# A gated cross-attention block on eight cores: high/low parts for all feed-forward weights, a residual centred by the matrix engine

## The chip, the cores and the metric

The kernel runs on all eight cores of one Trainium2 chip. Each core takes one of eight batch elements and works alone; no data pass between cores. The metric is the device time of the slowest core in microseconds (us). The engines are called PE (matrix products; PEld is its weight load), DVE (vector), ACT (activations), POOL (general) and SP (issues transfers). Each executes its own program in order; semaphores tie them together.

## The reference

Per batch element, with x of 128 tokens × 256 and a context y of the same shape:

```python
x = x + tanh(g_xattn) * xattn(layernorm(x), y)
x = x + tanh(g_ffn) * ffn(layernorm(x))
```

`xattn` takes the 128 tokens as width: 16 heads of 8 rows each, length 256, logits q·k scaled by 1/sqrt(8), softmax, values from y. `ffn` is a mixture of eight experts of width 176 beside a shared one of width 352, 1760 columns in all: `silu(h @ gate) * (h @ up)`, weighted per token, times `down`. The router takes a softmax over eight logits, keeps the two best of four groups of two, and in them the two best experts, with their scores as weights. Everything is fp32.

## The kernel before

**Attention (lines 567 to 724 on PE).** Queries and keys are split into fp32r high and low parts and placed into `qs` and `ks`. Heads are handled in eight pairs. For each pair p: `scores(p)` on PE, `maxima(p)` on DVE (a reduction over 1024 columns, then a high and a low part of the maximum), `shift(p)` on PE (line 600: adds the maxima to the queries in PSUM, with filler products `busy` that fill PE's time), `shifted_queries(p)` on ACT (line 351, tile `qm`), `less_maxima(p)` on PE (line 614: four products into `STP`, interleaved with the scores of pair p + 3), and `exponentials(p)` on ACT (line 355, tile `probs`, 1024 columns; the last pair in two halves). `values(g, c)` multiplies with the values of a group of four heads, `attention_copy(g)` takes the result to `avsb` (groups 0, 1, 3 on ACT, group 2 on DVE), and `turn(g)` transposes it back. `residual(k)` on DVE (line 442) divides by the sums: part 0 has the tokens 0 to 95, part 1 the tokens 96 to 127, which come from group 3 (heads 12 to 15).

**Between attention and feed-forward.** PE makes the mean over the 256 features of x and of the attention's output (`input_mean`, `mean`, lines 702 to 710). DVE adds (x1T), subtracts the mean into `cT_hi` (fp32r) and `cT`, and makes `cT_lo`. The factor 1/std of the layer norm is applied later, as a scale, so `gate_up` can start from the centred tokens. PE transposes x1, DVE adds x, takes its statistics, POOL raises to the power −1/2 (line 315), and `fhalf`, `fsq`, `shw` follow on DVE.

**Feed-forward.** The columns are cut into five blocks of 352, 480, 416, 256 and 256. `gate_up(j)` (line 726) multiplies block j: for blocks 0 to 2 (`SPLIT = 3`) three fp32r products high×high, high×low, low×high; for blocks 3 and 4 one product in full fp32, which the trace shows as two instructions for each. ACT takes tanh (`gate_tanh`), DVE `gate_block(j)` and `up_block(j)`, PE transposes (`act_turn`), ACT copies the result to `hT` (`act_copy`), and `down(j)` multiplies with `wd` in full fp32 into half of PSUM tile `MR`. The eight router logits are the last columns of block 0's gate; the ranks are small DVE operations between the block work, on SBUF tiles.

**Weights.** SP issues all transfers at the start, the last is `wd`. POOL makes `wgu_hi` and `wgu_lo` of blocks 0 to 2 one after the other (lines 304 to 313), then waits for `f_ve` and does the power. ACT's program between the last exponentials and the feed-forward is this:

```python
            for c in range(TC):
                exponentials(PAIRS - 1, slice(c, c + 1))
            attention_copy(GROUPS - 1)
            ...
            gate_tanh(0)
```

PE's order in the feed-forward is written out by hand: blocks 0, 1, 2, `act_turn(0)`, block 3, `down(0)`, `act_turn(1)`, block 4, `act_turn(2)`, `down(1)`, `act_turn(3)`, `down(2)`, `act_turn(4)`, `down(3)`, `down(4)`.

Of the kernel before, what the change touches and what calls it, by code (L numbers as in the profile page):

```python
# [13 lines left out]
ALU = mybir.AluOpType  # L14
# [32 lines left out]
C_ID, C_L4, C_L8 = 0, 128, 144  # L47
C_ALL = 208
# [32 lines left out]
SPLIT = 3  # L81


def flamingo_kernel(nc, x, y, xT, yT, gates_in_dram, wgu_dram, wd_dram, consts, out):
    with ExitStack() as ctx:
# [6 lines left out]
        def sem(name):  # L92
# [8 lines left out]
        mean_of = sb("mean_of", [128, 128])  # L101
# [18 lines left out]
        qs = sb("qs", [128, GROUPS, L], F32R)  # L120
        qm = sb("qm", [128, GROUPS, L], F32R)
        ks = sb("ks", [128, GROUPS, L], F32R)
# [3 lines left out]
        probs = sb("probs", [128, HEADS, TC, L])  # L126
# [4 lines left out]
        x1T = sb("x1T", [128, TC, W])  # L131
        cT = sb("cT", [128, TC, W])
# [11 lines left out]
        nl = sb("nl", [W, 1])  # L144
# [4 lines left out]
        sc = sb("sc", [W, EXPERTS])  # L149
        gs = sb("gs", [W, 4])  # L150
        cmp4 = sb("cmp4", [W, 4, 2 * 4])
        rk4 = sb("rk4", [W, 4])
        m8 = sb("m8", [W, EXPERTS])
        cmp8 = sb("cmp8", [W, 8, 2 * 8])
        rk8 = sb("rk8", [W, EXPERTS])
        wk = sb("wk", [W, EXPERTS])
# [3 lines left out]
        wgu_hi = sb("wgu_hi", [128, weight_columns(SPLIT, 0)], F32R)  # L160
        wgu_lo = sb("wgu_lo", [128, weight_columns(SPLIT, 0)], F32R)
        wd = sb("wd", [128, NC, L])
        act_ = sb("act_", [W, FPAD])
        th = sb("th", [W, RING, max(BLOCKS)])
        tmp = sb("tmp", [W, RING, max(BLOCKS)])
        hT = sb("hT", [128, NC, W])
        yo = sb("yo", [W, L])
# [10 lines left out]
        w_high = [sem(f"w_high{j}") for j in range(SPLIT)]  # L178
        w_low = [sem(f"w_low{j}") for j in range(SPLIT)]
        c_high, c_low = sem("c_high"), sem("c_low")  # L180
        wd_in, out_done = sem("wd_in"), sem("out_done")
# [14 lines left out]
        a_rec, a_norm, x1T_done, mean_mm, c_done, x1_t, x1_sb = (  # L196
            sem(n) for n in ("a_rec", "a_norm", "x1T_done", "mean_mm", "c_done", "x1_t", "x1_sb"))
# [4 lines left out]
        gu_mm, th_done, tmp_done, act_done, act_t, hT_done, y_mm, y_done = (  # L202
            sem(n) for n in ("gu_mm", "th_done", "tmp_done", "act_done", "act_t", "hT_done", "y_mm", "y_done"))
# [25 lines left out]
        means = (S[1][:, 1, tokens_of[0]], AV[:, 1, tokens_of[1]])  # L229
        x1_bank = MR[:, 0, :]  # L230
# [45 lines left out]
        def _(pool):  # L276
# [6 lines left out]
            def placement(n, parts, sign):  # L283
# [15 lines left out]
            pool.wait_ge(v_in, 16)  # L299
            pool.wait_ge(gates_done, 1)  # L300
            pool.tensor_scalar(vt[:, :, :, 0:CH], vtok[:, :, :].rearrange("p c (h d) -> p c h d", d=CH),
                               tg[:, 0:1], 1.0, ALU.mult, ALU.mult).then_inc(vt_set, 1)

            def split(j, up):
                c = part_columns(j, up)
                pool.tensor_scalar(wgu_hi[:, c], wgu[:, c], 1.0, 1.0, ALU.mult, ALU.mult).then_inc(w_high[j], 1)  # L306
                pool.wait_ge(w_high[j], up + 1)
# [7 lines left out]
            pool.tensor_tensor(frs[:, :], fve[:, :], mhalf[:, :], ALU.pow).then_inc(f_rstd, 1)  # L315

        @block.scalar
        def _(act):
# [62 lines left out]
            def act_copy(j):  # L381
                act.wait_ge(act_t, j + 1)
                c = chunks_of(j)
                act.activation(hT[:, c[0]:c[-1] + 1, :], turned(j)[:, 0:128 * len(c)], ACT.Copy).then_inc(hT_done, 1)  # L384

            gate_tanh(0)
            gate_tanh(1)
            gate_tanh(2)
            act_copy(0)
# [7 lines left out]
        def _(dve):  # L397
            dve.memset(idle[:, :].bitcast(F32), 0.0).then_inc(idle_set, 1)  # L398
            dve.memset(mxs[:, :, :, :].bitcast(F32), 0.0).then_inc(dve_set, 1)
            dve.memset(mean_of[:, :], 1.0 / L).then_inc(dve_set, 1)  # L400
# [41 lines left out]
            def residual(k):  # L442
# [7 lines left out]
                dve.wait_ge(a_norm, k + 1)  # L450
                if k == 0:
                    dve.wait_ge(xT_in, 16)
# [3 lines left out]
            def centre(k, dst, done):  # L456
                tokens = tokens_of[k]
                mean = means[k].unsqueeze(1).to_broadcast([128, TC, tokens.stop - tokens.start])
                dve.wait_ge(mean_mm, k + 1)
                dve.wait_ge(x1T_done, k + 1)  # L460
                dve.tensor_tensor(dst[:, :, tokens], x1T[:, :, tokens], mean, ALU.subtract).then_inc(done, 1)
# [3 lines left out]
            for k in range(2):  # L465
                centre(k, cT_hi, c_high)
            for k in range(2):
                centre(k, cT, c_done)
            dve.wait_ge(c_high, 2)
            dve.wait_ge(c_done, 2)  # L470
            dve.tensor_tensor(cT_lo[:, :, :], cT[:, :, :], cT_hi[:, :, :].bitcast(F32), ALU.subtract).then_inc(c_low, 1)

            dve.wait_ge(x1_t, 1)
            dve.wait_ge(x_in, 16)
            dve.tensor_tensor(x1[:, :], x1_bank, xtok[:, :], ALU.add).then_inc(x1_sb, 1)
            dve.wait_ge(x1_sb, 1)
            dve.bn_stats(fst[:, :], x1[:, :]).then_inc(f_bn, 1)
# [3 lines left out]
            dve.tensor_scalar(fve[:, :], fmv[:, 1:2], EPS, None, ALU.add).then_inc(f_ve, 1)  # L481

            dve.wait_ge(gu_mm, 1)
            dve.tensor_reduce(nl[:, :], gate_bank(0)[:, FS:FS + EXPERTS], AX.X, ALU.max, negate=True).then_inc(nm_done, 1)
            dve.wait_ge(f_rstd, 1)
            dve.wait_ge(nm_done, 1)
            dve.tensor_tensor(nm[:, :], nl[:, :], frs[:, :], ALU.mult).then_inc(nm_done, 1)
            dve.tensor_scalar(fhalf[:, :], frs[:, :], 0.5, None, ALU.mult).then_inc(f_half, 1)
            dve.tensor_tensor(fsq[:, :], frs[:, :], frs[:, :], ALU.mult).then_inc(f_sq, 1)
            dve.wait_ge(f_sq, 1)  # L490
            dve.tensor_scalar(shw[:, :], fsq[:, :], 0.5, None, ALU.mult).then_inc(f_sh, 1)

            def router_scores():
# [3 lines left out]
                dve.tensor_scalar(sc[:, :], e8[:, :], er[:, 0:1], 0.5, ALU.mult, ALU.mult).then_inc(routed, 1)  # L497
                dve.wait_ge(routed, 2)
                dve.tensor_reduce(gs[:, :], sc[:, :].rearrange("p (g e) -> p g e", e=2), AX.X, ALU.max).then_inc(routed, 1)

            def compare(done, v, size, cmp):
                other = v.unsqueeze(1).to_broadcast([128, size, size])
# [5 lines left out]
            def rank(done, size, cmp, lower, rk):  # L508
# [4 lines left out]
                dve.tensor_reduce(rk, cmp[:, :, :], AX.X, ALU.add).then_inc(routed, 1)  # L513

            def keep_groups():
                dve.wait_ge(routed, 7)
                dve.scalar_tensor_tensor(m8[:, :].rearrange("p (g e) -> p g e", e=2),
# [333 lines left out]
```

## Time and profile before

| | us |
|---|---|
| three runs | 54.39, 54.35, 54.29; median 54.35 |
| the profiled execution | 54.48 |
| its span on core 6, the slowest | 52.6 |
| spans of the eight cores | 51.6 to 52.6 |
| PE busy | 46.9 (89%) |
| DVE busy | 29.4 (56%) |
| ACT busy | 22.6 (43%) |
| POOL busy | 21.5 (41%) |

The span runs from the first to the last instruction. Times of rows are counted from its start. A matmul's duration in a row includes its way through the array, and neighbours overlap; the pace is read from starts, or from a piece of the chain of waits, which has a start, a length and the number of instructions in it.

### The profile page before, as it was taken

Reading aid. Unit: us, or ns where it says so; the run is one execution under the profiler, and the core shown is the slowest. Engines: PE = TensorE matmul, PEld = TensorE weight load, DVE = VectorE, ACT = ScalarE, POOL = GpSimd, SP = SyncE. Lnnn points to the kernel's source line nnn. Section 1 sums busy time; section 2 is a strip of 40 time slices with the busy share of each in tenths; the row PEclk is TensorE's granted clock in tenths of the full one; section 3 lists DMA queues with packets and bytes.
Section 4 is the critical chain, followed back from the end, with each engine's and each line's share of the span. In section 5 each row is a group of like instructions: output and inputs, shape, how many; then the busy total and the mean of one; then the engine's idle time right before and its main releaser. Section 6 shows DMA issues by size and latency. Waiting matters only on the chain.

```text
span 52.6 us, 950 instructions; the slowest of 8 cores (51.6 to 52.6 us)
## 1 busy us (share of the span) xinstructions
PE 46.9 (89%) x345; PEld 37.0 (70%) x345; DVE 29.4 (56%) x88; ACT 22.6 (43%) x44; POOL 21.5 (41%) x29
## 2 busy tenths in 40 slices
PE   1999999999999999888999688999999999999900
PEld 1999687789878554552565566988998888888500
DVE  3436403999989999700027378579989957000030
ACT  0764148420977989799530200073244074023000
POOL 5537300399999999999992000400000000000000
DMA  0565999999999999930000000000000000000002
GB/s 0 146 155 89 310 302 303 286 295 299 281 291 350 369 343 338 349 142 0 0 12 0 0 0 6 0 0 0 0 0 0 0 0 0 12 0 0 0 0 100
DMA packets 1876, 6.29 MB, mean 119 GB/s; under 512 B 336, under 2 KB 1104, under 8 KB 1744
## 3 DMA queue, kind: packets, MB, share of 16 engines
q1 hardware_dynamic: 1584, 6.10, 37.7%
q10 hardware_dynamic: 288, 0.13, 1.0%
q8 instruction: 3, 0.05, 0.4%
q14 instruction: 1, 0.01, 0.0%
HBM read 6.10 MB, written 0.13 MB: 118 GB/s over the span
## 4 chain that ended last, share of the span: by engine, by line
PE 77%; ACT 11%; DVE 4%; issue 2%; DVEq 0%
PE S L746 15%; PE S L571 12%; PE MR L771 12%; ACT probs L357 8%; PE AV L571 8%; PE STP L632 5%; PE STP L746 4%; PE MR L605 3%; PE S L597 3%; PE S L663 2%; PE MR L654 2%; PE AV L654 2%; PE STP L761 2%; ACT avsb L349 2%; PE MR L610 2%
## 5 line engine op out<-in xcount | busy, mean ns | idle before, releaser
L308 POOL TENSOR_TENSOR wgu_lo<-wgu,wgu_hi 128x960 fp32r<-128x960 f32 (+3 forms) x6 | 11.8, 1974 | 0.5
L426 DVE TENSOR_REDUCE S<-S 128x4 f32<-128x1024 f32 x8 | 9.8, 1228 | 0.9 <-PE S L597 0.7
L357 ACT ACTIVATE probs<-STP 128x1024 f32<-128x1024 f32 (+1 forms) x9 | 8.3, 931 | 1.4 <-PE STP L632 1.2
L571 PE MATMUL S<-idle 128*128 128x256 f32 x27 | 6.3, 409 | 1.2 <-DVE idle L398 1.2
L771 PE MATMUL MR<-wd,hT 128*128 128x256 f32 (+1 forms) x28 | 6.7, 379 | 0.0
L571 PEld LDWEIGHTS S<-idle 128*128 128x128 f32 x27 | 5.6, 309 | 1.5 <-DVE idle L398 1.2
L771 PEld LDWEIGHTS MR<-wd,hT 128*128 128x128 f32 (+1 forms) x28 | 5.0, 190 | 0.6
L306 POOL TENSOR_SCALAR wgu_hi<-wgu 128x960 fp32r<-128x960 f32 (+3 forms) x6 | 5.4, 893 | 0.0
L632 PE MATMUL STP<-qm,ks 32*128 32x256 f32 x32 | 4.0, 323 | 0.8 <-ACT probs L357 0.6
L571 PE MATMUL AV<-idle 128*128 128x256 f32 x30 | 4.7, 289 | 0.0
L353 ACT ACTIVATE qm<-MR 64x256 fp32r<-64x256 f32 x8 | 3.0, 378 | 3.6 <-PE MR L610 3.6
L571 PEld LDWEIGHTS AV<-idle 128*128 128x128 f32 x30 | 4.0, 189 | 0.3
L597 PE MATMUL S<-ks,qs 32*128 32x256 f32 x32 | 4.0, 328 | 0.0
L654 PE MATMUL AV<-probs,vt 128*32 128x256 f32 x48 | 3.8, 391 | 0.0
L746 PE MATMUL S<-wgu,cT 128*128 128x256 f32 x16 | 3.8, 379 | 0.0
L632 PEld LDWEIGHTS STP<-qm,ks 32*128 32x128 f32 x32 | 2.5, 182 | 1.7 <-issue 1.5
L565 DVE SCALAR_TENSOR_TENSOR yo<-MR,tg,x 128x256 f32<-128x256 f32 x1 | 0.5, 484 | 5.3 <-PE MR L771 5.3
L384 ACT ACTIVATE hT<-STP 128x384 f32<-128x384 f32 (+1 forms) x3 | 1.6, 526 | 3.6 <-PE STP L761 3.6
L746 PEld LDWEIGHTS S<-wgu,cT 128*128 128x128 f32 x16 | 2.9, 190 | 0.3
L605 PEld LDWEIGHTS MR<-qs,identr 128*128 128x128 f32 x8 | 1.5, 186 | 2.3 <-issue 1.2
L605 PE MATMUL MR<-qs,identr 128*128 128x256 f32 x8 | 3.0, 372 | 0.1
L315 POOL TENSOR_TENSOR frs<-fve,mhalf 128x1 f32<-128x1 f32 x1 | 0.6, 556 | 5.7 <-DVE fve L481 5.7
(132 smaller groups left out, 82.1 us busy)
## 6 DMA issues: line engine op xcount, KB each, us to landing
wd<-wd_dram SPq DMA_DIRECT2D x1, 1792.0 KB, 18.9
wgu<-wgu_dram SPq DMA_DIRECT2D x2, 512.0 KB, 14.3
wgu<-wgu_dram SPq DMA_DIRECT2D x1, 960.0 KB, 9.6
wgu<-wgu_dram SPq DMA_DIRECT2D x1, 832.0 KB, 11.8
wgu<-wgu_dram SPq DMA_DIRECT2D x1, 712.0 KB, 6.7
xn<-x_dram SPq DMA_DIRECT2D x1, 144.5 KB, 2.7
yn<-y_dram ACTq DMA_DIRECT2D x1, 128.0 KB, 2.8
vtok<-yT_dram SPq DMA_DIRECT2D x1, 128.0 KB, 5.3
```

The lines of the kernel that those rows point to most:

```text
L306: pool.tensor_scalar(wgu_hi[:, c], wgu[:, c], 1.0, 1.0, ALU.mult, ALU.mult).then_inc(w_high[j], 1)
L308: pool.tensor_tensor(wgu_lo[:, c], wgu[:, c], wgu_hi[:, c].bitcast(F32), ALU.subtract).then_inc(w_low[j], 1)
L353: act.activation(qm[pair_rows(p), p // 2, :], shifted[pair_rows(p), :], ACT.Copy).then_inc(m_done, 1)
L357: act.activation(probs[:, 2 * p:2 * p + 2, c, :], STP[:, :, c, :], ACT.Exp).then_inc(exp_done, 1)
L426: dve.tensor_reduce(maxima_of(p), S[p % 2][:, :, :].rearrange("p h (c s) -> p (h c) s", s=L), AX.X, ALU.max, negate=True).then_inc(s_max, 1)
L571: pe.matmul(bank, idle[:, 0:128], idle[:, :], start=True, stop=True)
L597: return pe.matmul(S[p % 2][:, n, L * c:L * c + L], qs[r, g, 128 * c:128 * c + 128], ks[r, g, :], start=True, stop=True)
L605: pe.matmul(shifted, identr[:, :], qs[:, p // 2, :], start=True, stop=False)
L632: mm = pe.matmul(ST[n][:, c, :], ks[r, p // 2, 128 * c:128 * c + 128], qm[r, p // 2, :], start=True, stop=True)
L654: mm = pe.matmul(av_bank(g)[32 * i:32 * i + 32, :], vt[:, c, h, :], probs[:, h, c, :], start=(c == 0), stop=(c == TC - 1))
L746: mm = pe.matmul((up_bank if up else gate_bank)(j)[:, 0:width], tokens[:, c, :], w[:, c, :], start=(n == c == 0), stop=(n == len(parts) - ...
L771: mm = pe.matmul(y_bank, hT[0:K, c, :], wd[0:K, c, :], start=(c == 0), stop=(c == NC - 1))
```

## The change

- POOL makes high and low parts of all five blocks; only block 4's high part is made by ACT. `vt` moves between the two halves of block 0's split.
- `wd` gets high parts (ACT, four pieces of 4, 3, 3 and 4 chunks of 256 columns) and low parts (POOL, the same pieces, after the power). `down` is three fp32r products; its tokens get a high part (ACT, formerly `hT`) and a low part (DVE, `low_parts`).
- The centring is a product with I − 1/L for the own half and −1/L for the other, over x and over the attention's output, accumulated in PSUM. x1 is accumulated in PSUM as x · I plus the turned attention. DVE only splits the centred tokens.
- `fhalf`, `fsq` and `shw` are computed by POOL.
- The router's small tiles lie in PSUM (`MR`, first half), two of them in both memories.
- PE's order: `less_maxima(0)` right behind `scores(2)`, then `shift(1)`, `scores(3)`, `shift(2)`; fewer fillers; `centre(0, xTsb)` behind `turn(0)`; `turn(1)` behind the loop; `act_turn(0)` in the middle of block 2. On ACT `exponentials(0)` comes ahead of `shifted_queries(1)`.
- `wd_hi`, `wd_lo`, `th` and `tmp` take the place of `probs`, `qs`, `qm`, `ks` in SBUF.

```diff
@@ POOL
-            for j in range(SPLIT):
+            for j in range(NB):
                 pool.wait_ge(w_in[j], 16)
                 for up in range(2):
-                    split(j, up)
+                    if j < HIGH_ON_POOL:
+                        high(j, up)
+                    low(j, up)
...
             pool.wait_ge(f_ve, 1)
             pool.tensor_tensor(frs[:, :], fve[:, :], mhalf[:, :], ALU.pow).then_inc(f_rstd, 1)
+            pool.wait_ge(f_rstd, 1)
+            pool.tensor_scalar(fhalf[:, :], frs[:, :], 0.5, 1.0, ALU.mult, ALU.mult).then_inc(f_half, 1)
...
+            pool.wait_ge(wd_in, 16)
+            for n, c in enumerate(WD_PIECES):
+                pool.wait_ge(wd_high, n + 1)
+                pool.tensor_tensor(wd_lo[:, c, :], wd[:, c, :], wd_hi[:, c, :].bitcast(F32),
+                                   ALU.subtract).then_inc(wd_low, 1)
@@ ACT
             shifted_queries(0)
-            for p in range(PAIRS - 1):
+            exponentials(0)
+            shifted_queries(1)
+            for p in range(1, PAIRS - 1):
                 shifted_queries(p + 1)
                 exponentials(p)
...
             for c in range(TC):
                 exponentials(PAIRS - 1, slice(c, c + 1))
+            act.wait_ge(w_in[NB - 1], 16)
+            for up in range(2):
+                c = part_columns(NB - 1, up)
+                act.activation(wgu_hi[:, c], wgu[:, c], ACT.Copy).then_inc(w_high[NB - 1], 1)
+            act.wait_ge(wd_in, 16)
+            for c in WD_PIECES:
+                act.activation(wd_hi[:, c, :], wd[:, c, :], ACT.Copy).then_inc(wd_high, 1)
+
             attention_copy(GROUPS - 1)
@@ DVE
-                dve.tensor_tensor(x1T[:, :, tokens_of[k]], aT[:, :, tokens_of[k]], xTsb[:, :, tokens_of[k]],
-                                  ALU.add).then_inc(x1T_done, 1)
...
+            def high_part(k):
+                dve.wait_ge(c_mm, k + 1)
+                dve.tensor_copy(cT_hi[:, :, tokens_of[k]], centred[k]).then_inc(c_high, 1)
+
+            def low_part(k):
+                dve.wait_ge(c_high, k + 1)
+                dve.tensor_tensor(cT_lo[:, :, tokens_of[k]], centred[k], cT_hi[:, :, tokens_of[k]].bitcast(F32),
+                                  ALU.subtract).then_inc(c_low, 1)
...
             for k in range(2):
-                centre(k, cT_hi, c_high)
...
+                high_part(k)
+                low_part(k)
...
             for j in range(2, NB):
                 gate_block(j)
                 up_block(j)
+                low_parts(j - 1)
+            low_parts(NB - 1)
@@ PE
             scores(2)
-            busy(4, AV[:, 1, :])
+            less_maxima(0)
             shift(1)
-            for p in range(PAIRS):
+            scores(3)
+            shift(2)
+
+            def centre(k, v, first):
+                tokens = tokens_of[k]
+                for c in range(TC):
+                    for n in range(TC):
+                        mm = pe.matmul(centred[k][:, c, :], centre_own if n == c else centre_other[:, :], v[:, n, tokens],
+                                       start=(first and c == n == 0), stop=(not first and c == n == TC - 1))
+                return mm
+
+            for p in range(1, PAIRS):
                 less_maxima(p)
                 if p >= 2:
                     values((p - 2) // TC, p % TC)
-                if p == PAIRS - 1:
-                    turn(1)
                 if p + 2 < PAIRS:
                     shift(p + 2)
                 if p == PAIRS - 2:
                     turn(0)
...
+                    centre(0, xTsb, True)
+            turn(1)
+
             values(GROUPS - 1, 0)
             turn(2).then_inc(av_t, 1)
-            input_mean(1)
             values(GROUPS - 1, 1)
+            centre(1, xTsb, True)
+            pe.wait_ge(x_in, 16)
+            pe.matmul(x1_bank, ident, xtok, start=True, stop=False)
             turn(GROUPS - 1).then_inc(av_t, 1)
-            mean(0)
-            mean(1)
+            for k in range(2):
+                pe.wait_ge(a_norm, k + 1)
+                centre(k, aT, False).then_inc(c_mm, 1)
             for c in range(TC):
-                mm = pe.transpose(x1_bank[:, 128 * c:128 * c + 128], aT[:, c, :], ident)
-            mm.then_inc(x1_t, 1)
+                mm = pe.matmul(x1_bank[:, 128 * c:128 * c + 128], aT[:, c, :], ident, start=False, stop=(c == TC - 1))
+            mm.then_inc(x1_mm, 1)
...
             def down(j):
-                pe.wait_ge(hT_done, j + 1)
+                pe.wait_ge(h_high, j + 1)
                 if j == 0:
-                    pe.wait_ge(x1_sb, 1)
-                    pe.wait_ge(wd_in, 16)
...
+                    pe.wait_ge(w8_done, 1)
+                chunks = chunks_of(j)
+                pe.wait_ge(wd_low, sum(c.start <= chunks[-1] for c in WD_PIECES))
+                for n, (tokens, weights) in enumerate(((hT_hi, wd_hi), (hT_hi, wd_lo), (hT_lo, wd_hi))):
+                    if n == 2:
+                        pe.wait_ge(h_low, j + 1)
```

## Rows read from the trace of the kernel before

**Rows 1.** All cores: span and granted clock of the slowest.
```profile
core 6: 52.6 us, clock 1.000
```

**Rows 2.** Chain of waits: start (us), length (us), engine, tile, line, instructions.
```profile
1.17 4.42 PE S L571 x19
...
14.03 0.71 PE AV L571 x6
...
25.11 0.50 PE STP L632 x4
...
26.55 0.42 PE S L704 x4
...
27.91 0.37 PE AV L704 x4
...
32.42 4.18 PE S L746 x20
36.60 2.29 PE STP L746 x12
...
44.20 1.73 PE MR L771 x8
...
49.97 0.48 DVE yo L565
```

**Rows 3.** Timeline of ACT, 22 to 34: start, us, operation, [idle before, releaser].
```profile
25.65 1.09 ACT L357 ACTIVATE probs<-STP 128x512 f32<-128x512 f32 x2 [0.68 <-PE STP L632]
28.91 0.38 ACT L349 ACTIVATE avsb<-MR 128x256 f32<-128x256 f32 x1 [2.17 <-PE MR L654]
```

**Rows 4.** ACT's groups, shapes apart: | busy us, mean ns | idle.
```profile
L357 ACT ACTIVATE probs<-STP 128x1024 f32<-128x1024 f32 x7 | 7.2, 1026 | 0.8 <-PE STP L632 0.6
...
L357 ACT ACTIVATE probs<-STP 128x512 f32<-128x512 f32 x2 | 1.1, 596 | 0.7 <-PE STP L632 0.7
...
L324 ACT ACTIVATE yh<-yn 128x256 fp32r<-128x256 f32 x1 | 0.4, 417 | 0.5 <-DMA yn<-y_dram 0.5
```

**Rows 5.** Timeline of all engines at the opening of the attention.
```profile
11.35 0.38 ACT L353 ACTIVATE qm<-MR 64x256 fp32r<-64x256 f32 x1 [1.52 <-PE MR L610]
...
13.22 0.38 ACT L353 ACTIVATE qm<-MR 64x256 fp32r<-64x256 f32 x1 [1.49 <-PE MR L610]
...
13.65 0.39 PE L605 MATMUL MR<-qs,identr 128*128 128x256 f32 x1
13.65 1.03 ACT L357 ACTIVATE probs<-STP 128x1024 f32<-128x1024 f32 x1
```

**Rows 6.** Stage after 24.5: PE, PEld, DVE, ACT, POOL busy, clock, DMA share, GB/s.
```profile
24.50:50.00 25.50, 24.22 (x148) 19.57 (x148) 13.46 (x53) 7.35 (x16) 3.93 (x4) 1.00 0.01 2
```

**Rows 7.** Timeline of PE, 23 to 33.
```profile
24.39 0.44 PE L663 MATMUL S<-cst,avsb 128*128 128x128 f32 x2
...
29.35 0.44 PE L663 MATMUL S<-cst,avsb 128*128 128x128 f32 x2 [0.50 <-ACT avsb L349]
...
31.34 0.56 PE L746 MATMUL S<-wgu_hi,cT_hi 128*128 128x360 f32 x2
```

**Rows 8.** Timeline of DVE between attention and feed-forward.
```profile
32.28 0.42 DVE L475 TENSOR_TENSOR x<-MR,xn 128x256 f32<-128x256 f32 x1
...
34.97 0.16 DVE L495 RECIPROCAL er<-es 128x1 f32<-128x1 f32 x1 [0.26 <-ACT e L373]
...
39.26 0.96 DVE L544 SCALAR_TENSOR_TENSOR act_<-tmp,w,S 128x176 f32<-128x176 f32 x3
```

**Rows 9.** Timeline of POOL, 24 to 36.
```profile
26.00 1.96 POOL L308 TENSOR_TENSOR wgu_lo<-wgu,wgu_hi 128x832 fp32r<-128x832 f32 x1
```

**Rows 10.** POOL's groups, shapes apart.
```profile
L308 POOL TENSOR_TENSOR wgu_lo<-wgu,wgu_hi 128x960 fp32r<-128x960 f32 x2 | 4.5, 2244 | 0.2
...
L306 POOL TENSOR_SCALAR wgu_hi<-wgu 128x960 fp32r<-128x960 f32 x2 | 2.0, 1007 | 0.0
```

**Rows 11.** The fillers' line L571: durations in ns, min/median/max, first and last start.
```profile
L571 PEld LDWEIGHTS S<-idle x27: 186/330/338, 1.2 to 8.1; 128*128 128x128 f32 x27
```

More of the change, by code:

```diff
@@ L177, in flamingo_kernel @@
         w_in = [sem(f"w_in{j}") for j in range(NB)]
-        w_high = [sem(f"w_high{j}") for j in range(SPLIT)]
-        w_low = [sem(f"w_low{j}") for j in range(SPLIT)]
+        w_high = [sem(f"w_high{j}") for j in range(NB)]
+        w_low = [sem(f"w_low{j}") for j in range(NB)]
         c_high, c_low = sem("c_high"), sem("c_low")
+        wd_high, wd_low = sem("wd_high"), sem("wd_low")
         wd_in, out_done = sem("wd_in"), sem("out_done")
@@ L383, in act_copy @@
                 c = chunks_of(j)
[L384 removed]
+                act.activation(hT_hi[:, c[0]:c[-1] + 1, :], turned(j)[:, 0:128 * len(c)], ACT.Copy).then_inc(h_high, 1)
             gate_tanh(0)
             gate_tanh(1)
+            act_copy(0)
             gate_tanh(2)
[L389 removed]
             gate_tanh(3)
@@ L465, in _ @@
             for k in range(2):
-                centre(k, cT_hi, c_high)
[L467 to L477, printed above, removed]
+                high_part(k)
+                low_part(k)
+            dve.wait_ge(x1_mm, 1)
+            dve.bn_stats(fst[:, :], x1_bank).then_inc(f_bn, 1)
             dve.wait_ge(f_bn, 1)
@@ L481, in _ @@
             dve.tensor_scalar(fve[:, :], fmv[:, 1:2], EPS, None, ALU.add).then_inc(f_ve, 1)
+            dve.tensor_copy(x1[:, :], x1_bank).then_inc(x1_sb, 1)
             dve.wait_ge(gu_mm, 1)
-            dve.tensor_reduce(nl[:, :], gate_bank(0)[:, FS:FS + EXPERTS], AX.X, ALU.max, negate=True).then_inc(nm_done, 1)
+            dve.tensor_reduce(nl, gate_bank(0)[:, FS:FS + EXPERTS], AX.X, ALU.max, negate=True).then_inc(nm_done, 1)
             dve.wait_ge(f_rstd, 1)
             dve.wait_ge(nm_done, 1)
[L487 to L491, printed above, removed]
+            dve.tensor_tensor(nm[:, :], nl, frs[:, :], ALU.mult).then_inc(nm_done, 1)
             def router_scores():
@@ L614, in less_maxima @@
             def less_maxima(p):
-                ahead = p + 3
+                ahead = p + 3 if p else PAIRS
                 pe.wait_ge(m_done, p + 1)
@@ L734, in gate_up @@
                         pe.wait_ge(act_done if up else tmp_done, j - RING + 1)
-                    if j < SPLIT:
-                        pe.wait_ge(w_low[j], up + 1)
-                        parts = ((cT_hi, wgu_hi), (cT_hi, wgu_lo), (cT_lo, wgu_hi))
-                    else:
-                        parts = ((cT, wgu),)
+                    pe.wait_ge(w_low[j], up + 1)
                     width = BLOCKS[j] if up else gate_width(j)
-                    for n, (tokens, weights) in enumerate(parts):
+                    for n, (tokens, weights) in enumerate(((cT_hi, wgu_hi), (cT_hi, wgu_lo), (cT_lo, wgu_hi))):
                         if n == 2 and j == 0 and up == 0:
-                            pe.wait_ge(c_low, 1)
+                            pe.wait_ge(c_low, 2)
                         w = weights[:, part_columns(j, up)].rearrange("p (c n) -> p c n", n=width)
@@ L746, in gate_up @@
                             mm = pe.matmul((up_bank if up else gate_bank)(j)[:, 0:width], tokens[:, c, :], w[:, c, :],
-                                           start=(n == c == 0), stop=(n == len(parts) - 1 and c == TC - 1))
+                                           start=(n == c == 0), stop=(n == 2 and c == TC - 1))
                     mm.then_inc(gu_mm, 1)
+                    if j == 2 and not up:
+                        act_turn(0)
             def act_turn(j):
@@ L776, in _ @@
                 gate_up(j)
-            act_turn(0)
             gate_up(3)
```

155 lines of the change are left out of this document (78 added, 77 removed).

## The prediction

> **What bounds the kernel now.** I read four views, in this order. All cores: core 6 is the slowest, its span is 52.6 us [rows 1], and that execution took 54.48 us, so 1.88 us lie around the span. It stands 0.13 us above the median of 54.35; my sum is made against 54.48, and 0.13 is taken off at the end. Then the chain of waits: from 32.42 us it is nothing but PE until DVE's last operation at 49.97 [rows 2], so the feed-forward part is bound by PE's instruction stream. Third, the timeline of ACT: its last exponentials end at 26.74 (25.65 + 1.09), it idles 2.17 us, and at 28.91 copies `avsb` of group 3 [rows 3]. PE stands still for that copy: 0.50 us before `turn(3)` [rows 7]. ACT's idle time looks free, but it ends in an instruction on the path. Last, the opening of the attention, for what sets the start of each exponential [rows 5].
>
> **Attention's start.** Before, `less_maxima(0)` came behind `shift(1)` and its fillers, and exp(0) at 13.65. After, it waits only for `qm` of pair 0, ready at 11.35 + 0.38 = 11.73 [rows 5]; four products take 0.50 [rows 2], so exp(0) starts near 12.33, 1.3 us earlier. But exp(0) now stands ahead of `shifted_queries(1)` in ACT's queue: it ends at 13.36 (1.03 long [rows 4]) and `qm` of pair 1 at 13.76, which ended at 13.60 before (13.22 + 0.38). PE's `shift(2)` waits for exactly that; it began at 13.65 [rows 5] and will at 13.80. Behind it come the same fillers and products, so the 1.3 us are given back at once and exp(1) is **0.16 later** (other bound: 0). The later pairs repeat the old loop.
>
> **Attention's end on PE.** `centre(0, xTsb)` is eight instructions of 96 columns; four such took 0.42 in the chain [rows 2], so 0.84. They stand behind `turn(0)` (24.39 [rows 7] + 0.37) and ahead of `less_maxima(7)`, which began at 25.11 [rows 2] and now does at 25.60: the last exponentials come 0.49 later, by both terms 0.65, and end at 27.39. PE's own stretch from there to the end of `values(3, 1)` was 3.74 (to 28.85) and loses the two `input_mean` pieces of 0.42 and 0.37 [rows 2]: it ends at 25.76 + 2.95 = 28.71. For itself the new order would start `avsb` 0.14 to 0.16 earlier.
>
> **ACT's copies, the largest term.** Between the last exponentials and `attention_copy(3)` ACT's program now holds six Copy activations: two of 512 columns (`wgu_hi` of block 4), then 1024, 768, 768 and 1024 (`wd_hi`), 4608 columns. Queued behind them are the `avsb` copy and, waiting for it, `turn(3)`, `residual(1)`, `centre(1)` and `gate_up(0)`, which needs both token parts. 1024 columns took 1.026, 512 took 0.596, a copy of 256 from SBUF to fp32r 0.417 [rows 4]; the first two give 0.84 ns per column. As whole durations: 2 × 0.60 + 2 × 1.03 + 2 × 0.81 = 4.88. Back to back they overlap: two of 512 took 1.09 [rows 3], so the second added 0.49, and 2 × 0.49 + 2 × 0.92 + 2 × 0.71 = 4.24. An SBUF source cost 0.04 more than PSUM (0.417 against the 0.38 of `avsb`): 4.48. I take 4.5, as the six follow one another without a wait; 4.2 and 4.9 are the ends. The weights are there: hardly a transfer is under way after 24.5 [rows 6]. So `avsb` starts at 27.39 + 4.5 = 31.89, not 28.91: **+2.98**, the attention's terms included.
>
> The Trainium skill, ScalarE: Activation LUTs, "What ACT_TABLE_LOAD costs", has 186 ns + 0.833 ns per element and 93 ns of overlap between neighbours. By it the six come to about 4.4 us, an estimate; the rows' slope agrees.
>
> **From `avsb` to the first gate product.** Before, 28.91 to 31.34 = 2.43 [rows 3, 7]. After: `turn(3)` 0.44 behind `avsb`'s start, 0.37 for it, sixteen instructions of `centre(0, aT)` and `centre(1, aT)` at 0.11 = 1.76, four of x1 against `ident` 0.44; together 3.01, **+0.58**. DVE's `rec` and `aT` lie beside `centre(0, aT)`, and `high_part(1)` beside the x1 products. If these cover poorly, +0.2 more.
>
> **The feed-forward part**, from the first gate product to the last `down`, was 49.94 (0.03 ahead of DVE's last operation [rows 2]) − 31.34 [rows 7] = 18.60.
> - Twelve fp32r instructions of 416 columns took 2.29, 0.191 each [rows 2]; 352 columns at 2.4 GHz are 0.027 less, 0.165. The `cT_lo` products began 1.08 behind the first (32.42), and four instructions ahead of them need 0.66: a stall of 0.42 that goes, since `low_part(1)` is done by then. **−0.42**.
> - Blocks 3 and 4: 16 instructions of fp32 at 0.216 (eight of `down`, the same shape, took 1.73 [rows 2]) become 24 of fp32r with 256 columns. Six fillers of that form took 0.71, 0.118 each [rows 2]; continued from 0.191 it would be 0.124. I take 0.118, the row of the same shape: 3.46 − 2.83, **−0.63**.
> - `down`: 28 at 0.216 become 42 at 0.118: 6.05 − 4.96, **−1.09**. At 0.124 both together give 0.40 less.
> - DVE counted from the first gate product: the router's reciprocal was at +3.63 (34.97 [rows 8]) and comes at about +2.5, as x1's add (0.42 [rows 8]) leaves the path, `bn_stats` reads PSUM, and `fhalf`, `fsq`, `shw` go to POOL. 0.33 of doubled small operations and 0.42 of `low_parts(0)` are added before `up_block(1)`, which lands at +7.4; it was +7.9 (39.26). `act_turn(1)`, due on PE at +9.3, finds it done: 0. If reads from PSUM cost DVE 0.05 each it is still in time; without that cover, up to +0.4. The other `low_parts` (0.42 to 0.69) stand beside `down`; the last, 0.55, beside six products worth 0.71.
> - Added waits of PE: `w8_done` ahead of `down(0)`, with `act_turn(1)` queued behind it, set at +7.0 and due at +8.6; `x1_sb` ahead of block 2, set at +1.4, due at +4.6. `act_turn(0)` inside block 2 issues the same two transposes. All 0.
>
> Together **−2.14**.
>
> **POOL.** Per column 1.05 ns for a high half and 2.34 for a low one (1.01 and 2.24 us at 960 [rows 10]). Blocks 0 to 2 ended at 27.96 [rows 9] and end near 27.5 with `vt` moved in between; block 3 adds 3.8, block 4's low half 2.6, so 34. `f_ve` comes near 35.8, so the `pow` queued behind is not held. The four `wd_lo` pieces, 8.4 us, run from 37 to 45.5; `down(3)` needs the last at about 49.5: 4 us of cover. The 64 KB more of constants land ahead of their first critical use: 0.
>
> **Sum.** 2.98 + 0.58 − 2.14 = +1.42; 54.48 + 1.42 − 0.13 = 55.77, so **55.8**. Its own range, from the bounds −0.3/+0.4 (ACT), −0.16/0 (start), +0.2, +0.4 (0.124), +0.4 (DVE), not all at once: 55.3 to 56.7.
>
> **Rivals.**
> 1. *PE's clock falls in the new gap.* PE would be idle from about 29.9 to 32.3, 2.4 us, against 0.50 before. For it: the fillers' weight loads took 330 ns at the start and 186 later [rows 11], the levels of 1.2 and 2.4 GHz (the granted clock reads 1.000 throughout, so the pace is the sign), so a fall can cost half the pace. Against: no gap of this trace shows one. The first stretch, 19 fillers in 4.42 [rows 2], ran at 0.233 each, not 0.118; a stretch like it loses 2.2 us, with 1.5 to 3 as ends: 57.3 to 58.8, **58.0**. The Trainium skill, TensorE: Matmul & The Clock Gate, "HAM oscillation — how this bites in real kernels", warns of idle gaps of this kind; no row here shows it. Chance 0.10.
> 2. *The router waits behind POOL's long subtractions.* `er` goes from SBUF to SBUF while POOL works on the first `wd_lo` piece of 2.4 us. Held until that ends it is 2 us late, and `act_turn(1)` 1.6: **57.4**. In the old trace POOL's last long piece ended at 27.96 [rows 9], so it is silent on this. The Trainium skill, SBUF — State Buffer, "SBUF: two separate sides", lets DVE and GpSimd exclude each other for a whole instruction, but only for certain operands; the router's pairs have one in PSUM now. Chance 0.08.
> 3. *Faster: the copies fit into the gap.* With 1.3 us for all six, `avsb` starts at 28.75: 54.48 − 0.16 + 0.58 − 2.14 − 0.13 = **52.6**. The point that decides is 3.1 us for the six: below it the loss is under the 1.56 gained. Against it: that is 0.67 ns per column where the rows have 0.84. Chance 0.05.
> 4. *The fp32r products bring no pace*, because weight loads or DVE bind: 1.72 lost, **57.5**. For it: DVE has 2.6 us more to do here. Against it: the fillers' 0.118. Chance 0.07.
>
> **How the numbers follow.** The forecast has 0.70. The range 54.9 to 57.5 takes in rivals 2 and 4 and leaves out the clock and the fast case. Faster by over 0.2% (0.11 us, about what a measurement of this kernel can tell from no change): rival 3 and a little for several good bounds at once, 0.06. Within 0.2%: 0.03. Slower: 0.91.
>
> **What would show it.** Right: ACT without a gap from 27.4 to 31.9 and `avsb` directly behind `wd_hi`; PE idle over 2 us until it; exp(0) near 12.3 but exp(1) near 15.5; `less_maxima(7)` near 25.7; `down` at 0.12 per instruction. Wrong: copies at under 0.7 ns per column; filler weight loads of 330 ns, or their like, behind the gap; idle time of DVE ended by POOL; PE waiting for `wd_low`.

## The result, and the profile after

| | before | changed |
|---|---|---|
| executions, us | 54.29 to 54.39 | 60.58, 61.35, 61.43, 66.72 |
| median | 54.37 | 61.39 |
| profiled execution, its span | 54.48, 52.6 | 60.58, 58.4 |
| spans of the eight cores | 51.6 to 52.6 | 54.9 to 58.4 |

The changed kernel is slower: ratio 1.122 (1.109 to 1.134). No ratio in this document counts an execution in which one die ran over 1% longer than the other at a lower clock, or which took over 1.5% more than the fastest of its kernel; here these are 61.43 and 66.72 us. The direction was forecast; the size was not: 55.8 was said, 57.5 was the upper end.

The reason stands in the strips of the page. Changed kernel, core 1, 40 slices of 1.46 us, busy share and granted clock of PE in tenths:

```profile
PE   1999999995999998999996099999999999999910
...
PEclk9999999998559999999999985555799999999999
```

The clock falls twice, near 14.2 us and near 34.7 us, the first time in the slice in which PE had little to do (the 5), the second time in the slice behind the one in which it had nothing (the 0). Before, it was 1.000 on every core [rows 1]. The same in stretches of core 1 (length, then busy PE, PEld, DVE, ACT, POOL, then the granted clock, DMA share, GB/s):

```profile
13.00:14.00 1.00, 0.40 (x5) 0.20 (x4) 0.93 (x4) 0.79 (x2) 0.92 (x2) 1.00 1.03 336
14.00:15.00 1.00, 1.00 (x6) 1.00 (x7) 1.00 (x1) 0.00 (x0) 1.00 (x2) 0.61 0.95 315
...
17.00:18.00 1.00, 1.00 (x9) 1.00 (x7) 0.97 (x2) 0.57 (x1) 1.00 (x1) 0.69 1.15 373
...
32.00:33.00 1.00, 0.00 (x0) 0.00 (x0) 0.00 (x0) 1.00 (x2) 1.00 (x2) 1.00 0.00 0
34.00:35.00 1.00, 1.00 (x10) 1.00 (x10) 0.52 (x3) 0.00 (x0) 0.00 (x0) 0.85 0.00 0
35.00:36.00 1.00, 1.00 (x6) 1.00 (x6) 0.63 (x2) 0.00 (x0) 0.00 (x0) 0.50 0.00 0
...
40.00:41.00 1.00, 1.00 (x5) 1.00 (x5) 0.58 (x4) 0.76 (x3) 1.00 (x1) 0.50 0.00 0
```

On this core each fall lands when PE is already busy again: nothing to do at 32, and the full level until 34.7. 0.50 is the level of 1.2 GHz, 1.00 that of 2.4 GHz. The cores differ (view of all cores, changed kernel): only cores 1 and 6 have the first fall, and all eight have the second. They also begin the attention at different times: `shift(0)` starts at 8.86 to 9.76 us on the six that keep their clock in the opening, and at 9.94 and 10.11 on the two that lose it. So a time of one core is held against that of another by its distance from `shift(0)`.

```profile
core 1: 58.4 us, clock 0.912
...
core 4: 54.9 us, clock 0.969
...
core 6: 58.3 us, clock 0.911
```

What opens the second gap is ACT's queue. Timeline of ACT, changed kernel, core 1; it answers to [rows 3]:

```profile
27.74 1.08 ACT L377 ACTIVATE probs<-STP 128x512 f32<-128x512 f32 x2 [1.20 <-PE STP L664]
28.71 1.15 ACT L392 ACTIVATE wgu_hi<-wgu 128x512 fp32r<-128x512 f32 x2
29.75 3.46 ACT L395 ACTIVATE wd_hi<-wd 128x1024 fp32r<-128x1024 f32 x4
33.12 0.38 ACT L369 ACTIVATE avsb<-MR 128x256 f32<-128x256 f32 x1
```

The idle 2.17 us have been filled, with 4.41 us of copies, and PE pays. Timeline of PE, changed kernel (the bracket is its idle time, 0.50 in [rows 7]); the first row is its last work ahead of the gap:

```profile
30.99 0.68 PE L753 MATMUL STP<-xn,cst 128*128 128x256 f32 x2
33.55 0.44 PE L695 MATMUL S<-cst,avsb 128*128 128x128 f32 x2 [1.88 <-ACT avsb L369]
```

The chain of waits of the changed kernel, core 1, answers to [rows 2]; it now runs through ACT's copies, and the pieces of PE that lie in a fall are longer:

```profile
14.26 1.21 PE AV L603 x6
...
27.27 0.45 PE STP L664 x3
...
28.83 1.03 ACT wgu_hi L392 x2
29.86 3.35 ACT wd_hi L395 x4
33.22 0.28 ACT avsb L369
...
37.49 6.44 PE S L777 x24
...
50.76 1.44 PE MR L808 x12
...
55.78 0.48 DVE yo L597
```

Six fillers took 0.71 before [rows 2] and take 1.21 here; `down`, behind both falls, runs at 0.12 per instruction (1.44 for 12) as forecast.

### The profile page after: what moved, and what is told of

It is laid out like the page before. It is cut to its first block, busy times and chain, and to the rows that moved or that the text cites. A ratio compares the mean times of both kernels' runs of the same rounds, so it can differ in the third digit from the quotient of the medians.

```text
span 58.4 us, 1038 instructions; the slowest of 8 cores (54.9 to 58.4 us)
## 1 busy us (share of the span) xinstructions
PE 51.5 (88%) x379; PEld 43.0 (74%) x379; DVE 31.0 (53%) x89; ACT 26.9 (46%) x50; POOL 36.3 (62%) x42
## 4 chain that ended last, share of the span: by engine, by line
PE 74%; ACT 19%; issue 1%; DVE 1%
PE S L777 16%; PE S L603 11%; ACT probs L377 9%; PE MR L808 9%; PE STP L664 6%; PE AV L603 6%; ACT wd_hi L395 6%; PE STP L777 4%; PE S L730 3%; PE AV L730 3%; PE MR L637 3%; PE S L629 2%; PE AV L686 2%; PE STP L794 2%; ACT wgu_hi L392 2%; PE STP L759 2%
## 5 line engine op out<-in xcount | busy, mean ns | idle before, releaser
L311 POOL TENSOR_TENSOR wgu_lo<-wgu,wgu_hi 128x512 fp32r<-128x512 f32 (+4 forms) x10 | 16.8, 1690 | 0.7
L334 POOL TENSOR_TENSOR wd_lo<-wd,wd_hi 128x1024 fp32r<-128x1024 f32 (+1 forms) x4 | 8.3, 2118 | 0.0
L306 POOL TENSOR_SCALAR wgu_hi<-wgu 128x960 fp32r<-128x960 f32 (+4 forms) x8 | 6.6, 823 | 2.7 <-DMA wgu<-wgu_dram 2.7
L777 PE MATMUL S<-wgu_hi,cT_hi 128*128 128x256 f32 (+3 forms) x16 | 4.9, 397 | 0.0
L777 PE MATMUL S<-wgu_hi,cT_lo 128*128 128x256 f32 (+3 forms) x16 | 4.4, 361 | 0.0
L777 PE MATMUL S<-wgu_lo,cT_hi 128*128 128x256 f32 (+3 forms) x16 | 4.4, 360 | 0.0
L603 PE MATMUL AV<-idle 128*128 128x256 f32 x22 | 4.2, 338 | 0.0
L408 ACT ACTIVATE th<-S,fhalf 128x256 f32<-128x256 f32 (+2 forms) x4 | 2.2, 540 | 3.0 <-PE S L777 2.9
L777 PEld LDWEIGHTS S<-wgu_hi,cT_hi 128*128 128x128 f32 x16 | 3.5, 242 | 0.1
```

The costliest lines, as they stand in the source:

```text
L334: pool.tensor_tensor(wd_lo[:, c, :], wd[:, c, :], wd_hi[:, c, :].bitcast(F32), ALU.subtract).then_inc(wd_low, 1)
L603: pe.matmul(bank, idle[:, 0:128], idle[:, :], start=True, stop=True)
L777: mm = pe.matmul((up_bank if up else gate_bank)(j)[:, 0:width], tokens[:, c, :], w[:, c, :], start=(n == c == 0), stop=(n == 2 and c == TC ...
```

## The experiments

Each is an edit of the changed kernel or of the kernel before, timed beside the kernel before on the same chip (its median 54.38 to 54.49 in all). Theory Q was by then: the copies hold up `avsb` by 3 us, and the gap that this tears into PE's work costs the clock besides.

### Changed kernel, copies behind `avsb`

```diff
-            <six copies>
             attention_copy(GROUPS - 1)
+            <six copies>
```

> The changed kernel with ACT's six copies moved behind the avsb copy of group 3; nothing else. Theory Q (queue and clock together): the copies delay avsb by 3 us, and the 2 us of idle PE that follow are what lets its clock fall near 34 us. Then avsb starts near 28.8 on a core whose opening is undisturbed, PE's gap is about 0.5 us, no half clock behind 30 us, and the time is 53.0 to 54.8 (the upper end if the opening's fall of the clock stays on a core). Rival R (the fall near 34 has nothing to do with the gap, but with the long stretch of work): half clock for about 3 to 6 us remains in the feed-forward part, 56 or more. The fall near 14.7 us on single cores must stay, as the opening is untouched.

Measured: 54.97 us in the profiled execution, spans 51.7 to 52.8, no core under 0.995; the other three 56.48 to 57.12. The second fall is gone, so rival R is out. The slower executions left no rows, only a mean clock for each core: one or two cores stand at 0.937 to 0.969, the others at 0.998 or above. That the opening's fall makes them slower fits but is not shown by this run. Even the best one is above the expected 54.8. The timeline of POOL tells why:

```profile
31.54 3.78 POOL L311 TENSOR_TENSOR wgu_lo<-wgu,wgu_hi 128x512 fp32r<-128x512 f32 x3
35.28 0.55 POOL L325 TENSOR_TENSOR frs<-fve,mhalf 128x1 f32<-128x1 f32 x1
```

The power of the layer norm has no idle time ahead of it: it stands behind three low parts, and the chain of waits of this run goes over it into the router. In the changed kernel POOL waited 4.93 us for `f_ve` at this place, so this queue was hidden only because everything else was late. The opening is untouched here: PE waits 0.60 us for `qm` ahead of `shift(2)` on all eight cores, as it does in the changed kernel, and none of the eight falls in this profile. So the wait alone does not bring the fall.

### Changed kernel, the gap on PE filled

```diff
             pe.matmul(x1_bank, ident, xtok, start=True, stop=False)
+            busy(16, ST[1][:, 0, :])
```

> The changed kernel with 16 filler products (1.9 us at 0.12) on PE behind x1's first product, where PE waits for avsb; ACT's queue as it is. Theory Q: the clock stays at its full level from 30 us on, avsb is still about 3 us late, the feed-forward part takes 16.5 us from the first gate product: 55.8 where the opening is undisturbed, up to 57.5 on a core with the opening's fall. Rival R: the half clock behind 34 us stays and the time is 60 or more.

Measured: 55.72 us in the profiled execution, in which no core fell at either place; the others 57.38 to 58.60. The slower ones have one to six cores at 0.939 to 0.967, so what the 16 useless products are worth is read better from the next two runs, where the opening is filled in both. The profiled execution is the change as it was costed in the prediction. Chain of waits, core 2:

```profile
29.78 1.91 PE STP L603 x16
31.69 0.40 PE S L695 x2
...
34.33 4.63 PE S L778 x24
...
48.83 1.94 PE MR L809 x15
50.77 0.02 issue
```

### Changed kernel, the opening filled

```diff
             scores(2)
+            busy(2, AV[:, 1, :])
             less_maxima(0)
...
             scores(3)
+            busy(5, AV[:, 1, :])
             shift(2)
```

> The changed kernel with fillers in the opening of the attention alone: two ahead of less_maxima(0), five behind scores(3). Theory Q: no core shows a half clock between 13 and 18 us; the later fall stays on all cores; spans of all cores like those of the undisturbed ones, 55 to 56.5, time 57.5 to 58.5. Rival: the opening's fall comes from something else than PE's idle 0.6 us near 13.3 us (the load of eight cores at once), and some cores still show it: 60 or more.

Measured: 59.03 us median (58.87 to 59.65), ratio 1.084 (1.076 to 1.091). In its profile all eight cores stand at 1.00 from 12 to 18 us, three of them with `shift(0)` at 10.02 to 10.11, as late as on the two that fell in the changed kernel; all eight have the late fall (mean clock 0.934 to 0.963), as theory Q wants. It is 0.5 us above the expected end, so the late fall alone is dearer on the slowest core than I had it, and the seven fillers cost 0.35 us themselves (below).

### Both filled

> Both sets of fillers, ACT's queue as in the changed kernel: what the change costs with the clock held. Theory Q: no half clock at all, avsb near 31.7, 55.6 to 56.0 (the sum on record, 55.8). Rival: ACT's queue costs nothing by itself once the clock is held (the feed-forward part gains more than thought), 53 to 54.

Measured: 56.0, 56.46 and 56.47 us, ratio 1.031 (1.023 to 1.039), clocks from 0.991, in the profile spans of 53.3 to 54.2. A fourth execution took 62.3, with one core at 60.1 and every clock at 1.000; it left no rows, and why is open. The rival is out: with the clock held, the kernel is still 2 us slower, of which 0.35 are the opening's fillers. Against the run before, the 16 fillers in the late gap gain 2.5 us (59.0 to 56.46).

Where a clock of 0.99 stands for a core that "kept" it, here and below, the profiles show the missing part behind PE's last product.

### Kernel before, six copies added ahead of `avsb`

```diff
+            for start, size in ((0, 2), (2, 2), (4, 4), (8, 3), (11, 3), (14, 4)):
+                act.activation(spare[:, start * L:(start + size) * L], wd[:, 0:size, :]..., ACT.Copy)
             attention_copy(GROUPS - 1)
```

> The kernel before, with six Copy activations of the change's sizes (512, 512, 1024, 768, 768, 1024 columns, from wd into a spare tile that nobody reads) ahead of the avsb copy of group 3. Theory Q: ACT is busy from 26.7 to 31.1, avsb starts at 31.1 instead of 28.9 (+2.2), PE idles 2.8 us, its clock then falls to half for 3 us or more on all cores, and the feed-forward part, which is bound by PE, loses 1.5 to 3.5 us more: 58 to 60.5. Rival (the fall belongs to the new feed-forward part or its load, not to the gap): the clock holds and the time is 56.4 to 56.9.

Measured: 58.25 us median (57.98 to 58.42), ratio 1.069 (1.065 to 1.074), all cores at 0.939 to 0.969. Stretches of its core 5, columns as above:

```profile
28.00:30.00 2.00, 0.69 (x10) 0.17 (x9) 0.82 (x3) 2.00 (x4) 0.00 (x0) 1.00 0.00 0
30.00:32.00 2.00, 0.70 (x4) 0.70 (x5) 0.00 (x0) 1.25 (x3) 0.00 (x0) 0.69 0.00 0
32.00:34.00 2.00, 2.00 (x11) 1.75 (x10) 1.37 (x6) 0.00 (x0) 0.00 (x0) 0.50 0.00 0
```

PE waits 2.60 us for `avsb` here, on all eight cores, and all eight fall, some inside the gap (core 5 near 30.9, gap until 31.3). The old kernel, with none of the new feed-forward part, loses its clock by such a gap.

### Kernel before, the six copies and 22 fillers

```diff
             values(GROUPS - 1, 1)
+            busy(22, ST[1][:, 0, :])
             turn(GROUPS - 1).then_inc(av_t, 1)
```

> As the run before, with 22 fillers (2.6 us) on PE in the gap, ahead of turn(3). Theory Q: no fall of the clock, only the queue's delay is left: 54.5 + 2.2 = 56.7, with 56.4 to 57.0 as bounds. Rival (the copies slow something else down, such as transfers or PE's reads): more than 57.5 with the clock at full.

Measured: 56.45 us median (56.23 to 56.56), ratio 1.038 (1.035 to 1.041), clocks from 0.995. So of the 3.9 us of the run before, 2.1 are ACT's queue and 1.8 the clock. ACT's timeline shows the six copies as one block:

```profile
26.30 4.51 ACT L371 ACTIVATE spare<-wd 128x512 fp32r<-128x512 f32 x6
30.71 0.37 ACT L350 ACTIVATE avsb<-MR 128x256 f32<-128x256 f32 x1
```

### Copies behind, power early, opening filled

```diff
@@ POOL, loop over the blocks
+                    if j == NB - 1 and up:
+                        <power, fhalf, fsq, shw>
                     low(j, up)
@@ ACT: copies behind avsb; PE: the seven fillers
```

> The changed kernel with ACT's copies behind avsb, POOL's power and its three followers ahead of the last low part of block 4, and the seven fillers of the opening. In the run with the copies behind alone, the chain of waits ran over POOL, whose power came at 35.3 although f_ve was ready near 32.5. Theory: with the power near 33 the feed-forward part is bound by PE again, 16.5 us from the first gate product at about 31.8, so PE ends near 48.3 and the time is 52.4 to 53.2, faster than before. Rival (DVE's router is the real bound there): 54 to 55 as with the copies behind alone.

Measured: 54.27 us (53.91 to 54.35 in ten executions), ratio 0.998 (0.996 to 1.001). Ten times without a fall, but not faster. PE's feed-forward part took 16.48 us and was the bound, as expected; it began at 33.07 and not at 31.8, as this core begins its attention 0.59 later than the slowest core of the run with the copies behind alone (`shift(0)` at 10.06 against 9.47), and as the fillers were not free (timeline of PE):

```profile
13.48 0.85 PE L604 MATMUL AV<-idle 128*128 128x256 f32 x5
14.17 0.38 PE L638 MATMUL MR<-qs,identr 128*128 128x256 f32 x1
```

`shift(2)` starts at 14.17, 4.11 behind this core's `shift(0)`; in the changed kernel it was 3.76 (13.87 − 10.11). The fillers cost 0.35.

### Copies behind, power early, queries first

```diff
             shifted_queries(0)
-            exponentials(0)
             shifted_queries(1)
+            exponentials(0)
```

in place of the seven fillers.

> As the run before, but without added fillers; instead ACT takes shifted_queries(1) ahead of exponentials(0), as the kernel before does, while PE keeps the changed order. Theory: qm of pair 1 is ready at 13.1 instead of 13.8, PE has no idle time of 0.6 us there, so the clock holds on all cores; exp(1) starts near 14.7 instead of 15.5, and the whole attention ends 0.7 us earlier: 51.6 to 52.5. Rival (DVE's maxima, one per 1.54 us, take over as the bound at once): no gain over the run before, 52.4 to 53.2, with the clock held. Rival (the opening's fall is not from that gap): single cores fall at 14 us and the time is 54 or more in most runs.

Measured: 53.55 us (53.35 to 53.77), ratio 0.985 (0.982 to 0.988), clocks from 0.995. Faster than both kernels, but 1 us short of the expectation: its chain of waits runs over POOL from 10.8 us on, and the power starts at 33.93 although `f_ve` was there at 32.44:

```profile
31.43 2.55 POOL L311 TENSOR_TENSOR wgu_lo<-wgu,wgu_hi 128x512 fp32r<-128x512 f32 x2
33.93 0.56 POOL L320 TENSOR_TENSOR frs<-fve,mhalf 128x1 f32<-128x1 f32 x1
```

### The power ahead of both low parts of block 4

The same kernel, with `and not up` in place of `and up` in POOL's condition.

> As the run with the copies behind, the power early and the queries first, but the power and its three followers stand ahead of both low parts of block 4. There, f_ve was ready at 32.45 and POOL came to the power only at 33.9, behind a low part that ACT's late high part had held. Theory: the power starts at 32.8, the router's reciprocal comes 1.1 us earlier, and PE alone bounds the feed-forward part: 52.3 to 52.9. Rival (POOL's low parts of wd, now 1.3 us later, become the bound at the last down products): no gain, 53.3 to 53.8.

Measured: 53.35 us (53.11 to 53.41, six executions), ratio **0.979** (0.976 to 0.982), the best version. Now POOL waits for `f_ve`, not the other way round:

```profile
33.07 0.55 POOL L320 TENSOR_TENSOR frs<-fve,mhalf 128x1 f32<-128x1 f32 x1 [1.25 <-DVE fve L502]
```

The chain of waits of the slowest core is PE alone from 25.20 to 48.52. The expected 52.3 to 52.9 was missed because it had been worked out for core 6 of the run before, the one that POOL held; a core that starts its attention later (here `shift(0)` at 9.94, there 9.47) does not wait for POOL. In the run before, too, the chains of the seven other cores have no piece of POOL from 24 us on, among them cores 3 and 5 with `shift(0)` at 10.01 and 9.97.

In the 20 executions of this run and the two before, in which PE does not stand idle ahead of `shift(2)`, no core's clock is under 0.989; with the copies behind alone, three of four executions had a core at 0.937 to 0.969.

### Changed kernel, queries first alone

> The changed kernel with one edit: ACT takes shifted_queries(1) ahead of exponentials(0). Theory: the idle stretch of PE at 13.3 us goes, no core shows a half clock between 13 and 18 us, exp(1) starts near 14.7; the late fall stays on all cores, as ACT's copies are where they were. Spans 54.3 to 55.5, time 56.5 to 57.8 against 60.6 to 61.4 of the changed kernel. Rival (the opening falls because fillers are gone, wherever ACT's order stands): single cores still fall at 14 us, time 59 or more.

Measured: 59.65 us (59.45 to 59.77), ratio 1.095 (1.090 to 1.099). The edit is the swap shown above and nothing else. All eight cores stand at 1.00 from 12 to 18 us: one swap of two lines on ACT closes the opening's gap. The expected 56.5 to 57.8 was missed, since the late fall grew, for a reason that no run shows: core 0 (span 57.6) is at half clock from about 31 to 41 us, core 4 (54.0) for some 3.4 us between 32 and 36. PE's wait ahead of the fall is 1.87 us on all eight. The other three executions left no rows, but in each one core has a mean clock of 1.000 and a span of 52.9 or 53.0, so not every core falls. Stretches of core 0:

```profile
30.00:32.00 2.00, 0.57 (x3) 0.57 (x4) 0.00 (x0) 1.38 (x3) 1.92 (x3) 0.72 0.00 0
...
38.00:40.00 2.00, 2.00 (x8) 2.00 (x8) 0.99 (x7) 0.90 (x3) 1.91 (x4) 0.50 0.00 0
40.00:42.00 2.00, 2.00 (x8) 1.67 (x8) 1.93 (x10) 0.12 (x1) 2.00 (x2) 0.72 0.00 0
```

### Kernel before without its two sets of four fillers

```diff
-            busy(4, AV[:, 1, :])
             shift(1)
...
-                    busy((6, 4, 6, 6)[p], AV[:, 1, :])
+                    busy((6, 0, 6, 6)[p], AV[:, 1, :])
```

> The kernel before without its two sets of four fillers, ahead of shift(1) and inside it. Theory: PE then idles two times 0.5 us near 12 us, and as in the changed kernel the clock falls to half on a core or two near 13 to 14 us in part of the runs, which costs 1.5 to 2 us: 55.5 to 56.5 in those. Rival (in the order of the kernel before these gaps are too short to matter): 54.3 to 54.6 as before in all runs, clock 1.000.

Measured: 53.98 us (53.69 to 54.15), ratio 0.991 (0.988 to 0.994), clocks from 0.994. My theory fell, at its first step: PE idles 0.16 us there and not two times 0.5 (timeline of PE, core 7), so what a wait of that length would do was not tried.

```profile
12.35 0.44 PE L610 MATMUL MR<-identr,mxs 128*128 128x128 f32 x2 [0.16 <-DVE mxs L434]
```

With the old order the fillers can go, nothing falls, and exp(0) starts at 13.26 where it started at 13.65 [rows 5], with `shift(0)` at 10.06 and 10.04. They stood on the path. With the run before, it was not their absence that opened the gap in the changed kernel but exp(0) ahead of `shifted_queries(1)`.

### The best version with four fillers instead of six

```diff
-                    busy((6, 0, 6, 6)[p], AV[:, 1, :])
+                    busy((4, 0, 4, 4)[p], AV[:, 1, :])
```

> As the run with the power first, but with four fillers instead of six inside shift(0), shift(2) and shift(3). In the chain of waits each set of six stands on the path with 0.71 us, and DVE's maxima need 1.54 us per pair where the rounds take 1.73. Theory: 0.2 us less in each of three rounds, PE stays busy enough, the clock holds: 52.7 to 53.0. Rival (with two fillers less per round the clock falls on some cores): 54 or more in part of the executions. Rival (the rounds are bound by DVE's maxima or by PE's later work): no gain, 53.2 to 53.5.

Measured: 53.14 us once, 66.25 to 66.50 in the other five. In the profile of one of these, cores 2 and 3 fall at 12 to 13 us and stay at half clock, core 2 until 46 us, while core 1 needs 50.0:

```profile
core 1: 50.0 us, clock 1.000
core 2: 64.2 us, clock 0.732
core 3: 59.1 us, clock 0.798
```

Two fillers fewer in three rounds gain 0.2 us at best, by one execution. The long fall is not explained. That it comes of the missing fillers fits the first rival, but it is another kind of fall than those above: PE has no wait between 8.5 us and the fall (core 2 is busy for 0.96 of the stretches from 11 to 12 and from 12 to 13). Cores 4 to 7 of this execution show a granted clock of 0.81 for a time, a level that no other profile here has. The other four executions of 66 us left no rows; in each, one or two cores have a mean clock of 0.73, up to two have 0.80, and the others 0.967 or more.

## Why the prediction was wrong

Point by point, starts from the timelines, `less_maxima(7)` and the ends from the chain of waits: the forecast beside core 1 of the changed kernel and beside the one execution in which the same kernel, with 16 fillers in the gap, kept its clock (core 2). Core 2 begins its attention 0.48 us earlier than the core that the forecast was made from, so its starts are compared by their distance from `shift(0)`:

| step | forecast | changed, core 1 | clock held, core 2 |
|---|---|---|---|
| `shift(0)` starts | 10.04, as before | 10.11 | 9.56 |
| exp(0) starts | 12.33 | 12.39 | 11.84 |
| `shift(2)` starts | 13.80 | 13.87 | 13.32 |
| `less_maxima(7)` starts | 25.60, with the 0.16 of the start 25.76 | 27.27 | 25.38 |
| six copies | 4.5 | 4.41 | 4.41 |
| `avsb` starts | 31.89 | 33.12 | 31.23 |
| `avsb` to first gate product | 3.01 | 4.03 | 2.89 |
| first gate product to last `down` | 16.46 | 18.61 | 16.65 |
| span | 54.0 | 58.4 | 53.6 |
| around the span | 1.88 | 2.18 | 2.12 |
| time | 55.8 | 60.58 | 55.72 |

**The attention's start and end: right.** The 1.3 us were given back at once, and `centre(0, xTsb)` held `less_maxima(7)`: 15.82 behind `shift(0)` on core 2, 15.72 forecast. **ACT's copies: right**, within 0.1, and the two runs with copies in the kernel before show the queue's share by itself, 2.1 us. **The feed-forward part: right in its mechanism, 0.19 short in size**, 16.65 against 16.46, so −1.95 and not −2.14. The term is `down`: its 42 instructions took 5.16 in the chain (0.71, 1.43, 1.08 and 1.94), 0.123 each, not 4.96. **POOL: right** that its `wd_lo` was hidden and that the power was not held. The forecast had POOL done with block 4 at 34 and `f_ve` at 35.8; once the copies stood behind `avsb` that cover was gone, and the power became the bound of the first repaired version and, on one core, of a later one. **Rival 2 did not happen**: the reciprocal `er` took 0.16 us in the changed kernel at 40.35, while POOL worked on `wd_lo` (39.67 to 48.01). **Rivals 3 and 4 did not happen** either.

**The step that failed is the one that rival 1 names**, "PE's clock falls in the new gap". The sum has no term for the clock: the fall was put at nothing and given a chance of 0.10, and it happened on all eight cores. I had argued "no gap of this trace shows one"; but the trace of before had only a gap of 0.50 us, so its silence on one of 2 us was no evidence. What the runs showed in its place: 1.88 us of PE waiting brought the fall on all eight cores of the changed kernel, and 2.60 us on all eight of the old kernel with the copies; products in the gap took it away in both. The Trainium skill, TensorE: Matmul & The Clock Gate, "HAM oscillation — how this bites in real kernels", warns of idle gaps, with a kernel whose waits for transfers last 3 to 5 us. These runs bear out the warning, at a shorter wait than in its example.

**Its price was mis-sized.** I had one stretch of 2.2 us, 3 at most. On core 1 the late fall cost 18.61 − 16.65 = 1.96 in the feed-forward part and 4.03 − 2.89 = 1.14 ahead of it, 3.1 together.

**And there was a second fall that I did not see at all**, in the opening. I had moved exp(0) and `qm` on ACT and had the new start of `shift(2)` right to 0.07, but did not ask what PE does meanwhile: it waits 0.60 us for `qm`. On core 1 that cost 1.37 us: from exp(0) to `less_maxima(7)` it needs 14.88 (12.39 to 27.27), core 4, which did not fall there, 13.51 (11.83 to 25.34). Which cores fall differs between executions of the same kernel, and the time is that of the slowest. Both falls together are 4.5 us; 58.4 − 4.5 = 53.9, within 0.1 the span that was forecast.

The remaining 0.3 us lie around the span: 2.1 to 2.3 in every profiled execution with the changed code, 1.8 to 1.9 in every profiled one with the code of before, those with edits included. Its cause was not tried.

That the execution with the clock held took 55.72, so near the 55.8, is in part luck: its cores began the attention early (core 2 by 0.48), which made up for the 0.24 around the span and the 0.19 of `down`.

## What to carry to other kernels

Before filling the idle time of an engine, look at what ends it: if that is an instruction on the path, put the filling behind it, and then follow each queue that the repair wakes (here POOL's power). For every wait that a change adds or lengthens on PE, ask not only what it delays but whether PE has work meanwhile; a gap can cost twice, and products that do nothing can be cheaper than it. Take fillers out one set at a time and over several executions: the same sort of filler was waste in one place (0.9% faster without) and worth 2.5 us in another.

## What the runs showed of the hardware

- A wait of PE of 1.9 us near 32 us cost its clock on all eight cores in three profiles (the changed kernel, the opening filled, the queries first), though in three executions without a profile one core each kept it. A wait of 0.60 us in the opening cost it on two of 24 cores in three profiles (the changed kernel, copies behind, gap filled): the two that had begun the attention last. Why these two is open.
- The fall lands inside the gap (core 0 with the queries first: near 30.9, gap until 31.4) or up to 2.1 us behind it (core 1 of the changed kernel: gap until 33.55, fall near 34.7; with the opening filled: core 3, gap until 32.5, fall near 34.6). The half clock lasted 3.4 us on core 4 and 6.8 on core 1 of the changed kernel, in the same execution. Equal programs had different costs on different cores.
- PE at half clock still reads as busy in the strip (9), since its instructions get longer; only the clock line tells.
- At the start the fillers run at 0.233 us each [rows 2, 11], twice the 0.118 of later, while the granted clock reads 1.00: there the pace is the better witness. It also sets when a core begins its attention: in the changed kernel the first 19 and the next 5 fillers took 4.42 and 1.35 us on core 1, 3.96 and 0.86 on core 7, which is 1.25 us ahead by `shift(0)`.
- ACT's Copy from SBUF to fp32r, back to back: six with 4608 columns in 4.40 to 4.41 us, 0.96 ns per column, on all cores of the seven profiles that have them ahead of `avsb`.
- An fp32 product of 256 columns costs PE 0.43 us (two instructions), three fp32r products of the same columns 0.36 (12 instructions in 1.44 us).
